# Seeding PSUM banks from ScalarE and keeping the normalised rows in channel blocks, in a two-layer convolution kernel

## The chip, the cores and the metric

The kernel runs on one core of a Trainium2 chip. The metric is the device time of one execution in microseconds; the figure compared is the median over several executions. TensorE is written PE, VectorE DVE, ScalarE ACT, GpSimd POOL, and SP is the engine that only issues transfers.

## What is computed

The input x is (8, 128, 128, 256): sample, height, width, channel. Two layers, each added to its input:

```python
x = x + L0(gn(x), ...)   # gn: group norm over 32 groups of 8 channels
x = x + L1(gn(x), ...)   # spherical-harmonic filter, 32 x 32 modes
# L0, h = h0 = f = gn(x):
g, g1 = relu(bn(dwconv3x3(h, wg))), relu(bn(dwconv3x3(h, wg1)))
gy, gx = sobel(h);  Dx, Dy = 1/(gy*gy/4+1), 1/(gx*gx/4+1)
ux = 0.5*(roll(g,1,width) - roll(g,-1,width)); vy = 0.5*(roll(g1,1,channel) - roll(g1,-1,channel))
Ax, Ay, Bx, By, E = .2*g, .2*g1, .2*Dx, .2*Dy, .2*(ux+vy);  D = 1/(1+2*Bx+2*By)
for _ in range(5):
    h, h0 = D*((1-2*Bx-2*By)*h0 - 2*E*h + (2*Bx-Ax)*roll(h,1,w) + (2*Bx+Ax)*roll(h,-1,w)
             + (2*By-Ay)*roll(h,1,c) + (2*By+Ay)*roll(h,-1,c)) + D*0.4*f, h
return relu(bn(h))
```

## The kernel before, in words

The program has six stages one after the other: statistics of x, constants (prep), **layer 0**, the spectral analysis, the mixing of modes, the synthesis. Layer 0 fills the span from about 545 to 15,860 us and is the only stage that the change touches apart from a few instructions in prep.

Layer 0 works on groups of four image rows (RG), with the width on the partitions and (row, channel) on the free axis. Each group is two **units** j of two rows (512 elements per partition): p = j mod 2 says which of the two buffers a unit uses. Each engine runs its own hand-written order, `half(j, p)`, once per unit, two per loop iteration (256 iterations). In `half(j, p)` every engine does steps 1, 2 and 3 of unit j, steps 4 and 5 of unit j-1, the coefficients of unit j+1 and the front part (transposes, convolution, Sobel) of unit j+2. I call the half with j odd (p = 1) **half A** and the one with j even (p = 0) **half B**.

- POOL (lines 535 to 557) makes the normalised rows: `norm_scaled` and `norm_shifted` (one multiply and one add on six rows into the single buffer `s6`) in half A, then `differences`; `pair_sums` and `smoothed` in half B. In between it does `old_sum` (three per unit) and `start_term`. Every one of them is a tensor_tensor with both inputs in SBUF, logged at line 490. Its order in half A: old_sum of step 4, norm_scaled, old_sum of step 5, norm_shifted, old_sum of step 3, start_term, differences.
- ACT `block_rows` (line 723, at the end of a half, for unit j+3) copies four of the six rows into `blocks4`, channels in blocks of 32. PE `turns` (864) transposes the blocks into the PSUM bank `turn`, ACT copies that to `convin`, and PE `conv` (874) does the 3x3 convolution as fp32 matmuls onto `cbank`. Its first matmul (878, bf16, through `row_pick`) puts the bias into the bank. ACT `relu` empties the bank into `ab`.
- `self_term` (894) makes b(c-1) - b(c+1) + a(w-1) - a(w+1) in `kbank` by three fp32 matmuls of 512 columns (901, 903, 905).
- DVE coefficients 1 to 8 (589): `tnewton`, `rcp`, `xy`, `one_minus_d`, two `minus_dab`, `co_self`, `co_src`; then `cross`. DVE `products` (643) multiplies h, for step 1 from `f` in SBUF and for the later steps from PSUM `h_bank`. `pm` (587) waits for ACT `v_of`, which closes ACT's chain relu, pads, square, v after the convolution.
- PE `accumulate` (925) sums the products through transposes in `sum_bank`; ACT `evacuate` copies it out, and PE `turn_back` (953) transposes it into `h_bank`.
- At the end of a unit ACT `output` (803) writes relu(bn(h)) to `out_turned` in SBUF, PE `turn_x` (961) transposes x into `turn`, and DVE `last` (668) adds the two into `x1_tile`; in half B DVE `x1_statistics` follows. SP waits for `x1_added` of the group, stores it, and then issues the loads of the next x2 and x6.

PE's order within a half (969 to 997): accumulate 1, turns h=0, self_term 0, turn_back 1, accumulate 4 (unit j-1), self_term 1 and 2, turn_back 4, **turns h=1**, accumulate 2, conv, turn_back 2, conv, accumulate 5 (j-1), sobel, turn_x, conv, shift, accumulate 3, shift, turn_back 3, conv, sobel. DVE's order (684 to 706): products 1, pm of j+1, products 4, coefficients 1 and 2, products 2, coefficients 3 to 6, products 5, coefficient 7, cross, products 3, coefficient 8, last, statistics.

## Time and profile before

| | |
|---|---|
| median of 3 runs | 19,493.54 us (19,486.03 to 19,505.28) |
| profiled execution | 19,517.08 us, span 19,515.3 us |
| PE busy | 17,887.3 us, 92% |
| PE weight load busy | 15,346.6 us, 79% |
| DVE busy | 15,530.6 us, 80% |
| ACT busy | 7,691.5 us, 39% |
| POOL busy | 6,726.3 us, 34% |
| DMA | 1,148.75 MB, mean 59 GB/s |

Busy time is the time in which an engine executes; it includes time in which an instruction is held up after it started. The shares are means over stages with different limits, so layer 0 has to be read by itself. In a timeline row an "x4" means four instructions drawn as one, and the bracket is the idle time before it and what ended it. The clock column gives the granted TensorE clock as a share of 2.4 GHz: 1.00 is 2.4 GHz and 0.50 is 1.2 GHz.

### The profile page before, as it was taken

How to read it: one execution, taken by the hardware profiler on the slowest of the kernel's cores; microseconds unless marked ns; L12 is line 12 of the kernel's file. 1: busy time of each engine (PE TensorE's matmuls, PEld its weight loads, DVE VectorE, ACT ScalarE, POOL GpSimd, SP SyncE). 2: the span in 40 equal slices, each digit the busy share in tenths (PEclk: the TensorE clock that was granted, in tenths of full speed). 3: DMA queues.
4: the chain of work that ended last, by engine and by line, in shares of the span. 5: the costliest groups of instructions: out<-in, count | busy, mean ns of one | idle time of the engine just before them, and what ended most of it. 6: DMA issues, size and time to landing. Idle time of an engine off the chain costs nothing. (4 is left out here: it accounts for less than half of the span.)

```text
span 19515.3 us, 370030 instructions
## 1 busy us (share of the span) xinstructions
PE 17887.3 (92%) x124807; PEld 15346.6 (79%) x125834; DVE 15530.6 (80%) x20080; ACT 7691.5 (39%) x14158; POOL 6726.3 (34%) x3601
## 2 busy tenths in 40 slices
PE   5899999999999999999999999999999988876888
PEld 4688888888888888888888888888888878876766
DVE  7899999999999999999999999999999951100033
ACT  0344444444444444444444444444444432200033
POOL 0344444444444444444444444444444420000011
PEclk9899999999999999999999999999999975555589
DMA  8000000000000100010000000001000012234377
GB/s 285 25 30 34 30 30 30 30 34 30 30 30 30 34 30 30 30 34 30 30 30 30 33 31 30 30 30 34 30 30 30 30 65 97 99 102 120 108 258 271
DMA packets 893718, 1148.75 MB, mean 59 GB/s; under 512 B 37952, under 2 KB 762176, under 8 KB 893376
## 3 DMA queue, kind: packets, MB, share of 16 engines
q1 hardware_dynamic: 856832, 1014.22, 16.0%
q0 software_dynamic: 36864, 134.23, 1.7%
q8 instruction: 14, 0.23, 0.0%
q14 instruction: 8, 0.07, 0.0%
HBM read 879.87 MB, written 268.44 MB: 59 GB/s over the span
## 5 line engine op out<-in xcount | busy, mean ns | idle before, releaser
L490 POOL TENSOR_TENSOR prod_old<-prod_old,co_src 128x512 f32<-128x512 f32 x1537 | 2152.9, 1401 | 4718.0 <-DVE prod_old L577 2001.1
L921 PE MATMUL sum_bank<-mats,prod_c 128*128 128x128 f32 x20504 | 2685.8, 274 | 533.1 <-DVE prod_c L577 526.5
L883 PE MATMUL cbank<-conv_w,convin 128*128 128x128 f32 x24720 | 3095.1, 275 | 54.0 <-issue 0.2
L883 PEld LDWEIGHTS cbank<-conv_w,convin 128*128 128x128 f32 x24720 | 3004.3, 192 | 39.5 <-issue 1.2
L921 PEld LDWEIGHTS sum_bank<-mats,prod_c 128*128 128x128 f32 x20504 | 2295.8, 141 | 654.4 <-DVE prod_c L577 654.4
L921 PE MATMUL sum_bank<-mats,prod_w 128*128 128x128 f32 x20504 | 2716.1, 276 | 18.1
L577 DVE TENSOR_TENSOR prod_c<-co_cross,h_bank 128x1020 f32<-128x1020 f32 (+1 forms) x4100 | 2629.2, 683 | 0.0
L577 DVE TENSOR_TENSOR prod_w<-co_cross,h_bank 128x1024 f32<-128x1024 f32 x2050 | 2492.1, 1216 | 0.0
L921 PEld LDWEIGHTS sum_bank<-mats,prod_w 128*128 128x128 f32 x20504 | 2318.3, 142 | 139.1 <-DVE prod_w L577 139.1
L801 ACT COPY h_turned<-sum_bank 128x512 f32<-128x512 f32 x2051 | 1202.6, 586 | 3099.9 <-PE sum_bank L921 3099.9
L490 POOL TENSOR_TENSOR s<-x,norm_scale 128x1536 f32<-128x1536 f32 x258 | 891.3, 3455 | 2483.9 <-DMA x<-in_x 2010.2
L958 PEld LDWEIGHTS h_bank<-mats,h_turned 128*128 128x128 f32 x8204 | 968.1, 141 | 872.9 <-ACT h_turned L801 451.5
L921 PE MATMUL sum_bank<-mats,prod_self 128*128 128x128 f32 x10252 | 1559.6, 275 | 0.0
L577 DVE TENSOR_TENSOR prod_self<-co_self,h_bank 128x512 f32<-128x512 f32 x2050 | 1399.0, 682 | 0.0
L1232 POOL DMA_DIRECT2D y<-sy_out x256 | 192.9, 753 | 3475.1 <-DVE sy_out L1326 3456.2
L958 PE MATMUL h_bank<-mats,h_turned 128*128 128x128 f32 x8204 | 1247.8, 275 | 0.0
L921 PEld LDWEIGHTS sum_bank<-mats,prod_self 128*128 128x128 f32 x10252 | 1219.4, 143 | 0.0
L577 DVE TENSOR_TENSOR co_cross<-xy,minus_dab 128x1024 f32<-128x1024 f32 x1028 | 1211.8, 1221 | 0.0
L1172 PE MATMUL obank<-spec,wl 128*128 x4096 | 890.9, 377 | 319.8 <-DMA wl<-in_L_conv_weights 305.5
L490 POOL TENSOR_TENSOR row_pair<-s 128x1280 f32<-128x1280 f32 x258 | 756.2, 2931 | 1235.2 <-DVE pm L580 1235.2
L1172 PEld LDWEIGHTS obank<-spec,wl 128*128 128x128 f32 x4096 | 889.3, 310 | 321.4 <-issue 321.4
L807 ACT ACTIVATE out_turned<-sum_bank,out_affine 128x256 f32<-128x256 f32 x1024 | 522.7, 560 | 1514.4 <-PE sum_bank L921 1514.4
(153 smaller groups left out, 31825.9 us busy)
## 6 DMA issues: line engine op xcount, KB each, us to landing
x<-in_x SPq DMA_DIRECT2D x514, 512.0 KB, 4.3
stat_rows<-in_x SPq DMA_DIRECT2D x256, 512.0 KB, 5.0
x_scratch<-x_tile SPq DMA_DIRECT2D x256, 512.0 KB, 2.8
an_rows<-x_scratch SPq DMA_DIRECT2D x256, 512.0 KB, 3.6
wl<-in_L_conv_weights SPq DMA_DIRECT2D x16, 8192.0 KB, 55.0
sy_rows<-x_scratch SPq DMA_DIRECT2D x256, 512.0 KB, 6.1
y<-sy_out POOLq DMA_DIRECT2D x256, 512.0 KB, 6.8
x<-in_x SPq DMA_DIRECT2D x516, 128.0 KB, 3.8
```

The source lines that it names most:

```text
L490: nc.gpsimd.tensor_tensor(out, a, b, op).then_inc(done, 1)
L577: nc.vector.tensor_tensor(out, a, b, op).then_inc(done, 1)
L801: nc.scalar.copy(h_turned[p][:], sum_bank[p][:]).then_inc(evacuated[p], 1)
L807: nc.scalar.activation(out_turned[:, h], sum_bank[p][:, h], ACT.Relu, scale=out_affine[:, 0, h:h + 1], bias=out_affine[:, 1, h:h + 1]).the ...
L883: mm = nc.tensor.matmul(cbank[:, :, :, g4 * CB:(g4 + 1) * CB], convin[:, g, dx:dx + P], conv_w[:, g, dx], start=False, stop=(g4 == NB_ // ...
L921: mm = nc.tensor.matmul(bank[:, h, r], tile[:, r, h * HALF:(h + 1) * HALF], mat(through), is_transpose=True, start=(start and h == 0 and r ...
L958: mm = nc.tensor.transpose(h_bank[p][:, r, h * HALF:(h + 1) * HALF], h_turned[p][:, h, r], mat("eye"))
L1172: mm = nc.tensor.matmul(obank[l][c][:, m].rearrange("p s b -> p (s b)"), wl[i][:, :, l, 2 * m + c], part, start=True, stop=True)
L1232: pool.dma_start(y_rows[:, bass.ds((t * NR + i) * RG, RG), :], out[i][:]).then_inc(stored[i], 16)
```

## The change

- The bias is no longer a matmul. ACT copies it (now fp32) into `cbank` (`bias_seed`, two per half), and the convolution's matmuls add onto it. One matmul ahead of the loop opens the bank.
- The third matmul of `self_term` is gone. ACT copies b(c-1) into `kbank` (`self_seed`, one per half), and two matmuls add onto it.
- ACT `output` writes the rectified sum into `turn` and PE `turn_x` transposes x onto it; `turn_x` now waits for `output`. DVE `last` is gone, and ACT `x1_copy` takes the sum to `x1_tile`.
- `s6` is kept as (channel block, row, 32 channels). ACT `block_rows` and `blocks4` are gone: PE `turns` reads `s6` itself. POOL writes and reads `s6` in runs of 32 elements. `norm_scaled` now waits for PE `turned` in place of ACT `blocks_ready`.

```diff
-            conv_bias = sb("conv_bias", [P, 2, 2, 2, HALF], BF16)
-            row_pick = sb("row_pick", [P, P], BF16)
+            conv_bias = sb("conv_bias", [P, 2, 2, 2, HALF])
...
-            s6 = sb("s6", [P, RG + 2, NLON])
+            s6 = sb("s6", [P, NB_, RG + 2, CB])
...
-            blocks4 = sb("blocks4", [P, NB_, 4, CB])
...
-            out_turned = sb("out_turned", turned_shape)
...
+            def rows_of(lo, hi):
+                return s6[:, :, lo:hi].rearrange("p g r c -> p r g c")
+            def by_block(ap):
+                return ap.rearrange("p r (g c) -> p r g c", c=CB)
...
-                    pool.wait_ge(S["blocks_ready"], n * 2)
+                    pool.wait_ge(S["turned"], n * 4)
                     pool.wait_ge(S["f_ready"], n * 2)
                     pool.wait_ge(S["norm_step"], n * NORM)
-                    tt(s6[:], x6[:], norm_scale[:, bass.ds(sample, 1), :].broadcast_to((P, RG + 2, NLON)), ALU.mult, S["norm_step"])
+                    tt(rows_of(0, RG + 2), by_block(x6[:]), by_block(norm_scale[:, bass.ds(sample, 1), :].broadcast_to((P, RG + 2, NLON))),
+                       ALU.mult, S["norm_step"])
...
-                    tt(s6[:], s6[:], norm_bias[:, bass.ds(sample, 1), :].broadcast_to((P, RG + 2, NLON)), ALU.add, S["norm_step"])
+                    tt(rows_of(0, RG + 2), rows_of(0, RG + 2), by_block(norm_bias[:, bass.ds(sample, 1), :].broadcast_to((P, RG + 2, NLON))),
+                       ALU.add, S["norm_step"])
...
-                    tt(row_diff[:], s6[:, 2:RG + 2], s6[:, 0:RG], ALU.subtract, S["norm_step"])
+                    tt(by_block(row_diff[:]), rows_of(2, RG + 2), rows_of(0, RG), ALU.subtract, S["norm_step"])
...
-                    tt(row_pair[:], s6[:, 0:RG + 1], s6[:, 1:RG + 2], ALU.add, S["norm_step"])
+                    tt(by_block(row_pair[:]), rows_of(0, RG + 1), rows_of(1, RG + 2), ALU.add, S["norm_step"])
...
-                def last(j, p):
-                    if p == 0:
-                        dve.wait_ge(S["x1_stored"], pair_of(j) * 16)
-                    dve.wait_ge(out_ready[p], pair_of(j) * 2 + 2)
-                    dve.wait_ge(S["x_turned"], j + 1)
-                    tt(x1_tile[:, :, UR * p:UR * (p + 1)], out_turned[:], turn[:].rearrange("c (h r) w -> c h r w", h=2),
-                       ALU.add, S["x1_added"])
...
-                        last(j - 1, o)
...
-                def block_rows(j, q):
-                    act.wait_ge(S["norm_step"], norm_count(j, 2))
-                    act.wait_ge(S["turned"], j * 2)
-                    nc.scalar.copy(blocks4[:], s6[:, UR * q:UR * q + 4].rearrange("p r (g c) -> p g r c", c=CB)) \
-                        .then_inc(S["blocks_ready"], 1)
...
-                    nc.scalar.copy(f[q][:], s6[:, 1 + UR * q:1 + UR * (q + 1)]).then_inc(S["f_ready"], 1)
+                    nc.scalar.copy(by_block(f[q][:]), rows_of(1 + UR * q, 1 + UR * (q + 1))).then_inc(S["f_ready"], 1)
...
+                def bias_seed(j, h):
+                    act.wait_ge(S["cbank_open"], 1)
+                    act.wait_ge(S["relu_done"], j * 2 + h)
+                    nc.scalar.copy(cbank[:], conv_bias[:, h]).then_inc(S["bias_set"], 1)
+                def self_seed(j, q):
+                    act.wait_ge(S["pads_ab"], j * 2 + 2)
+                    act.wait_ge(S["shifted_ready"], j * 2)
+                    nc.scalar.copy(kbank[:], ab[:, 1, UR * q:UR * (q + 1), 0:NLON]).then_inc(S["self_seeded"], 1)
+                def x1_copy(j, p):
+                    if p == 0:
+                        act.wait_ge(S["x1_stored"], pair_of(j) * 16)
+                        act.wait_ge(S["x1_stats"], pair_of(j) * 2)
+                    act.wait_ge(S["x_turned"], j + 1)
+                    nc.scalar.copy(x1_tile[:, :, UR * p:UR * (p + 1)], turn[:].rearrange("c (h r) w -> c h r w", h=2)).then_inc(S["x1_added"], 1)
...
                 def output(j, p):
                     act.wait_ge(accumulated[p], pair_of(j) * STEPS + STEPS)
-                    act.wait_ge(S["x1_added"], j)
+                    act.wait_ge(S["convin_ready"], j * 2 + 8)
                     for h in range(2):
-                        nc.scalar.activation(out_turned[:, h], sum_bank[p][:, h], ACT.Relu, scale=out_affine[:, 0, h:h + 1],
+                        nc.scalar.activation(turn[:, UR * h:UR * (h + 1)], sum_bank[p][:, h], ACT.Relu, scale=out_affine[:, 0, h:h + 1],
                                              bias=out_affine[:, 1, h:h + 1]).then_inc(out_ready[p], 1)
...
                     evacuate(j, p, 2)
                     old_coefficient(j + 1, o)
                     relu(j + 2, p, 0)
+                    bias_seed(j + 2, 1)
                     if previous:
                         output(j - 1, o)
                     square(j + 2, p, 0)
                     shifted(j + 1, o, 0)
                     evacuate(j, p, 3)
                     shifted(j + 1, o, 1)
+                    if previous:
+                        x1_copy(j - 1, o)
                     relu(j + 2, p, 1)
+                    bias_seed(j + 3, 0)
                     pads_ab(j + 2, p)
+                    self_seed(j + 2, p)
                     square(j + 2, p, 1)
                     v_of(j + 2, p)
-                    block_rows(j + 3, o)
...
-                def turns(j, h):
-                    pe.wait_ge(S["blocks_ready"], j + 1)
+                def turns(j, q, h):
+                    pe.wait_ge(S["norm_step"], norm_count(j, 2))
                     pe.wait_ge(S["convin_ready"], j * 2 + h)
                     if not (isinstance(j, int) and j < 4):
                         pe.wait_ge(S["x1_added"], j - 3)
                     for g in range(4):
-                        mm = nc.tensor.transpose(turn[:, g], blocks4[:, 4 * h + g].rearrange("p r c -> p (r c)"), mat("eye"))
+                        mm = nc.tensor.matmul(turn[:, g], s6[:, 4 * h + g, UR * q:UR * q + 4].rearrange("p r c -> p (r c)"), mat("eye"),
+                                              is_transpose=True, start=(g == 0), stop=True, skip_group_check=True)
                     mm.then_inc(S["turned"], 1)
...
                 def conv(j, h, blocks=range(NB_ // 2)):
                     if 0 in blocks:
                         pe.wait_ge(S["convin_ready"], j * 2 + h + 1)
-                        pe.wait_ge(S["relu_done"], j * 2 + h)
-                        nc.tensor.matmul(cbank[:].rearrange("p k r c -> p (k r c)"), row_pick[:],
-                                         conv_bias[:, h].rearrange("p k r c -> p (k r c)"), start=True, stop=False, skip_group_check=True)
+                        pe.wait_ge(S["bias_set"], j * 2 + h + 1)
...
-                def self_term(j, q, parts=range(3)):
+                def self_term(j, q, parts=range(3), seeded=True):
 
                     a, b = ab[:, 0, UR * q:UR * (q + 1)], ab[:, 1, UR * q:UR * (q + 1)]
                     if 0 in parts:
                         pe.wait_ge(S["pads_ab"], j * 2 + 2)
                         pe.wait_ge(S["relu_done"], j * 2 + 2)
-                        pe.wait_ge(S["shifted_ready"], j * 2)
-                        nc.tensor.matmul(kbank[:], mat("prev_minus_next"), a[:, :, inner], start=True, stop=False)
+                        if seeded:
+                            pe.wait_ge(S["self_seeded"], j)
+                        nc.tensor.matmul(kbank[:], mat("prev_minus_next"), a[:, :, inner], start=not seeded, stop=False, skip_group_check=True)
                     if 1 in parts:
-                        nc.tensor.matmul(kbank[:], mat("minus_eye"), b[:, :, 2:NLON + 2], start=False, stop=False)
-                    if 2 in parts:
-                        nc.tensor.matmul(kbank[:], mat("eye"), b[:, :, 0:NLON], start=False, stop=True).then_inc(S["self_done"], 1)
+                        mm = nc.tensor.matmul(kbank[:], mat("minus_eye"), b[:, :, 2:NLON + 2], start=False, stop=seeded, skip_group_check=True)
+                        if not seeded:
+                            mm = nc.tensor.matmul(kbank[:], mat("eye"), b[:, :, 0:NLON], start=False, stop=True, skip_group_check=True)
+                        mm.then_inc(S["self_done"], 1)
...
                 def turn_x(j, p):
                     pe.wait_ge(S["x2_loaded"], pair_of(j) * 16 + 16)
-                    pe.wait_ge(S["convin_ready"], j * 2 + 8)
+                    pe.wait_ge(out_ready[p], pair_of(j) * 2 + 2)
                     for h in range(2):
                         for r in range(UR):
-                            mm = nc.tensor.transpose(turn[:, UR * h + r], x2[:, UR * p + r, h * HALF:(h + 1) * HALF], mat("eye"))
+                            mm = nc.tensor.matmul(turn[:, UR * h + r], x2[:, UR * p + r, h * HALF:(h + 1) * HALF], mat("eye"),
+                                                  is_transpose=True, start=False, stop=True, skip_group_check=True)
                     mm.then_inc(S["x_turned"], 1)
...
                     if previous:
                         accumulate(j - 1, o, 4)
-                    self_term(j + 1, o, (1, 2))
+                    self_term(j + 1, o, (1,))
                     if previous:
                         turn_back(j - 1, o, 4)
-                    turns(j + 2, 1)
+                    turns(j + 2, p, 1)
                     accumulate(j, p, 2)
...
+                nc.tensor.matmul(cbank[:].rearrange("p k r c -> p (k r c)"), mat("eye"), conv_bias[:, 0].rearrange("p k r c -> p (k r c)"),
+                                 start=True, stop=True).then_inc(S["cbank_open"], 1)
```

## Rows read from the trace of the kernel before

**Rows 1.** Stretches, layer 0: stretch, length, busy of five engines, clock, DMA.
```profile
2000.00:15000.00 13000.00, 12482.96 (x91857) 10597.73 (x92730) 12447.04 (x15749) 5878.36 (x10937) 5553.37 (x2843) 0.99 0.09 31
```

**Rows 2.** Timeline of PE: start, length (us), engine, line, operation, [idle before, releaser].
```profile
8008.30 0.60 PE L921 MATMUL sum_bank<-mats,co_start 128*128 128x128 f32 x4
...
8026.90 1.09 PE L921 MATMUL sum_bank<-mats,prod_c 128*128 128x128 f32 x8 [1.66 <-DVE prod_c L577]
...
8039.26 0.60 PE L921 MATMUL sum_bank<-mats,co_start 128*128 128x128 f32 x4
...
8066.45 1.02 PE L891 MATMUL sbank<-row_smooth,mats 128*128 128x512 f32 x2
8067.31 0.60 PE L921 MATMUL sum_bank<-mats,co_start 128*128 128x128 f32 x4
...
8069.95 0.63 PE L871 MATMUL turn<-mats,blocks 128*128 128x128 f32 x4
...
8076.49 0.60 PE L871 MATMUL turn<-mats,blocks 128*128 128x128 f32 x4
```

**Rows 3.** Timeline of ACT around the same half.
```profile
8029.60 1.02 ACT L807 ACTIVATE out_turned<-sum_bank,out_affine 128x256 f32<-128x256 f32 x2 [3.70 <-PE sum_bank L921]
...
8064.84 0.59 ACT L797 COPY co_cross<-kbank 128x512 f32<-128x512 f32 x1 [0.28 <-PE kbank L915]
8066.65 0.60 ACT L758 ACTIVATE ab<-cbank 128x512 f32<-128x512 f32 x1 [1.23 <-PE cbank L883]
...
8068.14 0.63 ACT L776 ACTIVATE v<-q 128x512 f32<-128x512 f32 x1
8068.68 1.03 ACT L726 COPY blocks<-s 128x1024 f32<-128x1024 f32 x1
```

**Rows 4.** Timeline of DVE.
```profile
8052.03 1.29 DVE L580 SCALAR_TENSOR_TENSOR minus_dab<-one_minus_d,ab 128x512 f32<-128x512 f32 x2
...
8063.28 0.69 DVE L577 TENSOR_TENSOR x_tile<-out_turned,turn 128x512 f32<-128x512 f32 x1
...
8065.32 1.28 DVE L577 TENSOR_TENSOR prod_c<-co_cross,f 128x1020 f32<-128x1020 f32 x2
...
8068.91 0.69 DVE L580 SCALAR_TENSOR_TENSOR pm<-q,v 128x512 f32<-128x512 f32 x1 [0.58 <-ACT v L776]
...
8073.04 2.92 DVE L580 SCALAR_TENSOR_TENSOR tnewton<-pm,rcp 128x512 f32<-128x512 f32 x1
...
8080.12 2.50 DVE L580 SCALAR_TENSOR_TENSOR xy<-q,rcp 128x1024 f32<-128x1024 f32 x1
```

**Rows 5.** Timeline of POOL.
```profile
8035.17 1.65 POOL L490 TENSOR_TENSOR prod_old<-prod_old,co_src 128x512 f32<-128x512 f32 x1 [0.99 <-DVE prod_old L577]
...
8071.95 3.46 POOL L490 TENSOR_TENSOR s<-x,norm_scale 128x1536 f32<-128x1536 f32 x1 [7.46 <-DMA x<-in_x]
8076.85 1.28 POOL L490 TENSOR_TENSOR prod_old<-prod_old,co_src 128x512 f32<-128x512 f32 x1 [1.44 <-DVE rcp L580]
8078.08 3.46 POOL L490 TENSOR_TENSOR s<-s,norm_bias 128x1536 f32<-128x1536 f32 x1
```

**Rows 6.** Timeline of PE in the first pass, where the bias matmul is recorded.
```profile
575.12 0.38 PE L878 MATMUL cbank<-conv_bias,row_pick 128*128 128x512 bf16 x1 [0.78 <-ACT ab L758]
575.33 2.84 PE L883 MATMUL cbank<-conv_w,convin 128*128 128x128 f32 x24
```

**Rows 7.** PE groups of 2,000 to 15,000 us: count, busy us, mean ns, idle before.
```profile
L921 PE MATMUL sum_bank<-mats,prod_c 128*128 128x128 f32 x17496 | 2291.8, 274 | 455.8 <-DVE prod_c L577 450.6
...
L905 PE MATMUL kbank<-ab,mats 128*128 128x512 f32 x874 | 446.3, 592 | 0.0
```

**Rows 8.** PE after idle time, and a stretch of 20 us with its granted clock.
```profile
617.16 1.12 PE L871 MATMUL turn<-mats,blocks 128*128 128x128 f32 x4 [7.13 <-ACT blocks L726]
...
15755.32 1.82 PE L921 MATMUL sum_bank<-mats,prod_w 128*128 128x128 f32 x8
...
15740.00:15760.00 20.00, 17.82 (x122) 15.04 (x122) 19.77 (x24) 7.13 (x14) 11.19 (x6) 0.91 0.00 0
```

More of the change, by code:

```diff
@@ L8 @@
 F32 = mybir.dt.float32
-BF16 = mybir.dt.bfloat16
 ALU = mybir.AluOpType
@@ L855, in _ @@
                         shifted(0, 0, 1)
-                block_rows(2, 0)
+                    else:
+                        self_seed(1, 1)
+                bias_seed(2, 0)
                 half(0, 0, 1, previous=False)
```

36 lines of the change are left out of this document (13 added, 23 removed).

## The prediction

> **What bounds the kernel now.** I read the table of stretches first, then the groups of PE with their idle time, then the timelines of one loop iteration side by side. In layer 0 PE and DVE are each busy 96% of the time, ACT 45%, POOL 43%, at a clock of 0.99 [rows 1]. Two records per half of the matmul at line 905 are 437 halves in 13,000 us [rows 7], 29.75 us a half, 59.5 an iteration. So no single engine sets the time: the two full ones hand over to each other. Where, the timelines tell. In the iteration shown half A takes 30.96 us and half B 28.05 [rows 2]. Half B is PE's own work, without a gap. Half A is 2.9 longer, because PE stands before products 5 (the wait of 1.66 us at 8026.90) and, less, before products 2; over the stretch 455.8 us [rows 7]. From there PE runs through half B to the end of the convolution (8066.45); ACT goes relu, pads, square, v; DVE waits for v and starts pm at 8068.91 [rows 3, 4]; from pm DVE is without a pause up to products 5 of the next half A. That circle is the loop's length. Two of its steps in half A are not work: tnewton takes 2.92 us and xy 2.50 [rows 4], and each ends 0.55 and 1.08 us after a POOL instruction does (8071.95 + 3.46 = 8075.41; 8078.08 + 3.46 = 8081.54) [rows 5]. Their own length is 0.69 (pm, same shape) and about 1.2. A DVE instruction with both inputs in SBUF stands still while POOL works; products from PSUM beside the same POOL rows keep their length.
>
> The Trainium skill, SBUF — State Buffer, section Who interferes with whom, states this as a lock held for a whole instruction, and that issue order decides who blocks. By that rule the change, which moves POOL's instructions, has to be judged by where they land; the rows above agree.
>
> Below, T = 0 is the start of PE's half A (8067.31 in the trace) and all times are from there.
>
> **What is taken away.** PE loses one fp32 matmul of 512 columns, 0.86 us start to start (8066.45 to 8067.31, same shape [rows 2]), and two bias matmuls of 0.21 (575.12 to 575.33 [rows 6]): 1.29 us a half. DVE loses `last`, 0.6 of 0.69 [rows 4]. ACT loses the blocks copy, 1.03 [rows 3]. If all of PE's 1.29 counted, 512 halves would give 660 us. It does not, for four reasons.
>
> **One: turn_x waits for output.** ACT's two relus end 3.72 us after PE's prod_c of step 5 started (8030.62 against 8026.90 [rows 2, 3]). PE is at turn_x after 1.13 + 0.93 + 0.44 for the products and 0.86 for Sobel, 3.36. PE stalls some 0.4 us a half, and all of its later queue with it. No row shows ACT writing to PSUM; the nearest are its copies out of PSUM, 0.59, so I leave the length as it is. If it were 0.1 shorter each, 50 us in all. The Trainium skill, ScalarE: Activation LUTs, section Step-by-step: what each stage is for, calls PSUM the faster destination of an ACT instruction; no row here shows it. By it the stall would be a little under 0.4.
>
> **Two: v comes later.** Between relu and v ACT now has two more copies. Start to start one takes 0.54 (8068.14 to 8068.68 [rows 3]); self_seed also waits for the pads, 0.1. So pm, which waited for v already, moves from T + 1.60 (8068.91) to T + 2.77. It is on the circle. ACT has room elsewhere, but not here; x1_copy fits into the 1.23 us of idle time before relu [rows 3].
>
> **Three: the statistics wait for x1_copy.** ACT comes to it after the second shift, 8064.84 + 0.48, and is done at T - 1.4. DVE's two statistics (1.2 together) and then products 1 of half A follow at T - 0.1, where they stood at 8065.32 = T - 2.0 [rows 4]. PE's accumulate 1 needs all of products 1 and ends at 3.9, not 2.64 (8069.95 [rows 2]): 1.3 later, every half A.
>
> **Four, the largest: norm_scaled waits for PE.** The old wait asked for block_rows of unit 2n-1, done by ACT at the end of half B; POOL started at T + 4.64 (8071.95), held by its load [rows 5]. The new wait, turned >= 4n, asks for both `turns` of that unit, and the second stands in the same half A, behind accumulate 4. It ran at T + 9.18 (8076.49 [rows 2]); minus the 0.86 of line 905, plus the 1.3 of reason three, 9.6; with its own length POOL is released at 10.3. The load is no longer what is waited for: x1_copy triggers it 2 us later than `last` did (8063.28 + 0.69), so it lands near 6.6.
>
> Queued behind norm_scaled on POOL are old_sum of step 5 (1.25) and norm_shifted (3.46): 8.2 us of POOL work, which used to lie partly beside tnewton and products 2. DVE walks: pm 2.9, products 4 from 3.5 (3.53 long: 8069.52 to 8073.04), tnewton 7.0 at its own length, rcp, products 2 from 8.3, xy wanted at 11.9. Now xy, one_minus_d and both minus_dab, all with two inputs from SBUF, meet all of it: norm_scaled ends at 13.8; xy to 14.8; old_sum to 16.1; one_minus_d to 16.8; norm_shifted to 20.2; minus_dab 1.21 (8052.03 on [rows 4]) to 21.4; products 5, first part 1.28, to 22.7. If POOL's three pass without a break the end is 22.8. That POOL does get in between two of DVE's, and waits for one that runs, is seen at 8035.17: 1.65 instead of 1.28 [rows 5], behind co_src.
>
> Without waits PE comes to prod_c of step 5 at 15.95 (the 28.05 of half B less the 12.1 that follow there), less 0.86 and 0.21, plus 1.3: 16.2. It stands 6.5 us instead of 1.7. The rest of half A took 12.36 (8026.90 to 8039.26), less 0.21 for a bias, plus 0.4 for turn_x: 12.6. **Half A: 35.3.**
>
> **Half B.** pm at 2.77, products 4, rcp to 8.2, products 2, xy at 11.8, held 0.3 by row_smooth, products 5 from 15.2, first part done at 16.5. PE would be there at 14.9 and waits 1.6. 16.5 + 12.6 = **29.1**, against 28.05 now. The pair: 64.4 against 59.0 in the iteration shown.
>
> **The clock.** After an idle time of 7.13 us four transposes took 1.12 us where they take 0.63 [rows 8, 2]: 1.2 GHz, the lower of PE's two levels. In a stretch of layer 0 with a wait of 1.67 us the granted clock was 0.91 over 20 us, that is 3.6 us at the lower level, half of it, 1.8, lost, and prod_w took 1.82 instead of 1.09 [rows 8]. This happens now in some iterations only (mean 59.5, not 59.0). With 6.5 us idle in every half A I take it every time, right after the wait, where PE is the path: + 1.8. That makes 66.2. TensorE: Matmul & The Clock Gate, section HAM oscillation — how this bites in real kernels, in the Trainium skill describes the same pattern, and by it the clock is lost in every iteration.
>
> **Sum.** (66.2 - 59.5) x 256 = 1,715 us. Prep loses a dozen small DVE instructions, about 10. 19,517 + 1,705 = 21,222 for the profiled execution, which stands 24 us above the median of the runs: **21,200**. POOL's strided rows I cost at nothing, since the trace shows none: the multiply with a broadcast input and the plain add, 3.46 both [rows 5], say only that a zero step is free. Below nothing has no reason; above, runs of 32 could cost up to half as much again, which in half A is 3.5 us a pair, 900 us.
>
> **Rivals.**
> - *The clock holds.* Everything else as above, 64.4 + 0.2: 20,800. For it: 1.67 us of idle often did no harm. Chance 0.17.
> - *DVE keeps the port.* DVE's waiting instructions go first at each boundary and POOL only after minus_dab. Then xy 13.8, products 5 at 16.9, prod_c at 18.2, half A 30.9, pair 60.2 with some clock loss 60.7: 19,800. Against it: the gap of 0.14 us between one_minus_d and minus_dab and the row at 8035.17. 0.12.
> - *The other side: the late norm_scaled frees DVE.* It no longer holds tnewton (2.2 us now), and if DVE's four instructions from xy on get through ahead of it, the first part of products 5 is done at 16.4, both halves take 29.0, and the pair 58.0 with the clock held: (59.5 - 58.0) x 256 = 384 less, 19,100. It decides at the point where xy starts before norm_scaled; I have them at 11.9 and 10.3, so DVE would have to be 1.6 us earlier or PE's `turns` as much later, which the 1.3 of reason three, if it were larger, could do. 0.09.
> - *POOL is slower on runs of 32.* Half as much again: 22,100. 0.10.
> - *The change does not do what it says*, as where the sums in PSUM need the bank opened again: no effect on the time. 0.02, without a time of its own.
>
> **Chances.** The forecast has 0.50. The range goes from 19,750 to 22,000: it takes in the two cheaper rivals and most of the way to the slow one, and leaves out the faster side. A difference under 0.2% (39 us) can't be told from no change. Faster 0.09 is that rival; same 0.03 is the lower edge of the one in which DVE keeps the port, with the last rival; slower 0.88.
>
> **What would show it.** POOL's s<-x rows waiting for PE turn, not for DMA, and starting some 10 us into half A; xy and minus_dab as the stretched DVE rows and tnewton at 0.69; PE's idle before prod_c at 5 to 7 us once an iteration; granted clock near 0.95 in layer 0; pm waiting 1 us or more for v; statistics waiting for ACT. I am wrong if tnewton is still the long one, if PE's longest wait in layer 0 stays under 3 us, or if s rows of POOL differ from 3.46.

## The result, and the profile after

| | before | after |
|---|---|---|
| median | 19,492.92 us (4 runs) | 21,201.96 us (4 runs, 21,199.39 to 21,203.47) |
| ratio | | 1.0876, 95% interval 1.0857 to 1.0895 |
| span of the profiled execution | 19,515.3 us | 21,197.7 us |

The change costs 1,709 us. The stretch of layer 0 that [rows 1] shows for the kernel before (PE, PE weight load, DVE, ACT and POOL busy, then the granted clock) now reads:

```profile
2000.00:15000.00 13000.00, 11381.42 (x81955) 9526.27 (x81955) 11591.14 (x13791) 5802.91 (x11034) 5257.86 (x2561) 0.95 0.08 28
```

PE and DVE were busy 96% of it, each; now it is 88 and 89%. The groups count 788 `output` activations, two to a half, so 394 halves, 33.0 us each: a pair takes 65.99 us where it took 59.5. (65.99 - 59.5) x 256 = 1,661 us, nearly all of the loss; outside the loop little is left to explain.

PE's timeline of one half A, from T = 8036.32 to 8072.73, 36.41 us, the start of the half B before it, and two rows of the next half A:

```profile
8007.22 0.60 PE L926 MATMUL sum_bank<-mats,co_start 128*128 128x128 f32 x4
...
8036.32 0.60 PE L926 MATMUL sum_bank<-mats,co_start 128*128 128x128 f32 x4
...
8040.27 0.60 PE L875 MATMUL turn<-mats,s 128*128 128x128 f32 x4
...
8045.95 0.60 PE L875 MATMUL turn<-mats,s 128*128 128x128 f32 x4
...
8052.72 0.66 PE L926 MATMUL sum_bank<-mats,prod_old 128*128 128x128 f32 x4 [0.43 <-POOL prod_old L482]
8058.90 1.97 PE L926 MATMUL sum_bank<-mats,prod_c 128*128 128x128 f32 x8 [5.52 <-DVE prod_c L571]
8060.66 1.62 PE L926 MATMUL sum_bank<-mats,prod_w 128*128 128x128 f32 x8
...
8062.55 1.02 PE L894 MATMUL sbank<-row_diff,mats 128*128 128x512 f32 x2
8063.88 0.66 PE L971 MATMUL turn<-mats,x 128*128 128x128 f32 x4 [0.31 <-ACT turn L804]
...
8072.73 0.60 PE L926 MATMUL sum_bank<-mats,co_start 128*128 128x128 f32 x4
...
8124.41 1.97 PE L926 MATMUL sum_bank<-mats,prod_c 128*128 128x128 f32 x8 [5.52 <-DVE prod_c L571]
...
8139.07 0.60 PE L926 MATMUL sum_bank<-mats,co_start 128*128 128x128 f32 x4
```

The wait of 1.66 us before products 5 [rows 2] has become 5.52 us, and the matmuls behind it run slow: prod_w takes 1.62 us, not 1.09. The iteration shown is the shortest kind: three lengths follow each other through the stretch, with a half A of 36.41, 37.25 (8101.82 to 8139.07) and 37.04 us (8168.16 to 8205.20) and the same half B of 29.1; the mean half A is 36.90. POOL's and DVE's timelines of the same half A say why:

```profile
8047.02 3.44 POOL L482 TENSOR_TENSOR s<-x,norm_scale 128x1536 f32<-128x1536 f32 x1 [13.45 <-PE turn L875]
8050.42 2.25 POOL L482 TENSOR_TENSOR prod_old<-prod_old,co_src 128x512 f32<-128x512 f32 x1
8052.64 3.85 POOL L482 TENSOR_TENSOR s<-s,norm_bias 128x1536 f32<-128x1536 f32 x1
```

```profile
8035.07 1.29 DVE L665 BATCH_NORM_STATS2 stats<-x_tile 128x512 f32 x2 [2.64 <-ACT x_tile L749]
...
8039.20 0.69 DVE L574 SCALAR_TENSOR_TENSOR pm<-q,v 128x512 f32<-128x512 f32 x1
...
8043.33 0.68 DVE L574 SCALAR_TENSOR_TENSOR tnewton<-pm,rcp 128x512 f32<-128x512 f32 x1
...
8048.18 3.37 DVE L574 SCALAR_TENSOR_TENSOR xy<-q,rcp 128x1024 f32<-128x1024 f32 x1
8051.58 1.64 DVE L571 TENSOR_TENSOR one_minus_d<-xy 128x512 f32<-128x512 f32 x1
8053.35 4.29 DVE L574 SCALAR_TENSOR_TENSOR minus_dab<-one_minus_d,ab 128x512 f32<-128x512 f32 x2
```

POOL's norm_scaled starts at T + 10.70, not T + 4.64 [rows 5], released by PE's second `turns`. tnewton, which POOL used to hold to 2.92 us [rows 4], has its own 0.68. Instead the two engines take turns: norm_scaled ends (8050.46), xy ends 1.09 us later, old_sum ends (8052.67), one_minus_d ends 0.55 later, norm_shifted ends (8056.49), and only then the two minus_dab get through, 4.29 us where they need 1.29 [rows 4]. This is not one iteration's accident: minus_dab averages 1,436 ns over the 788 instructions of the stretch (689 in the kernel before).

The waits of the stretch: who waits for whom, us in total, times, longest.

```profile
POOL s L482 <- PE turn L875: 2651.1, 197, 13.5
...
PE sum_bank L926 <- DVE prod_c L571: 1377.9, 591, 5.5
...
DVE pm L574 <- ACT v L773: 558.5, 197, 2.8
DVE stats L665 <- ACT x_tile L749: 518.7, 197, 2.6
```

Each is there 197 times, once a pair (prod_c three times); before, PE's whole wait before prod_c was 455.8 us [rows 7]. The granted clock, as in [rows 8], over the 20 us that take in the wait, and over two stretches of 1 us inside the wait:

```profile
8040.00:8060.00 20.00, 14.05 (x109) 12.45 (x108) 19.80 (x20) 7.74 (x14) 11.45 (x5) 0.88 0.08 27
...
8054.00:8055.00 1.00, 0.00 (x0) 0.00 (x0) 1.00 (x1) 0.91 (x3) 1.00 (x1) 1.00 0.00 0
8055.00:8056.00 1.00, 0.00 (x0) 0.00 (x0) 1.00 (x1) 0.57 (x1) 1.00 (x1) 0.51 0.00 0
```

So the clock fell while PE still waited. It was back at 1.00 from 8062 on.

### The profile page after: what moved, and what is told of

The parts are those of the page before. It is cut to its first block and busy times, and to the rows that moved or that the text cites. A ratio compares the mean times of both kernels' runs of the same rounds, so it can differ in the third digit from the quotient of the medians.

```text
span 21197.7 us, 368736 instructions
## 1 busy us (share of the span) xinstructions
PE 18071.8 (85%) x123780; PEld 15327.0 (72%) x123780; DVE 16020.7 (76%) x19553; ACT 8355.2 (39%) x15699; POOL 7059.5 (33%) x3601
## 5 line engine op out<-in xcount | busy, mean ns | idle before, releaser
L926 PE MATMUL sum_bank<-mats,prod_c 128*128 128x128 f32 x20504 | 2939.5, 290 | 1793.2 <-DVE prod_c L571 1793.2
L926 PEld LDWEIGHTS sum_bank<-mats,prod_c 128*128 128x128 f32 x20504 | 2453.0, 149 | 2034.0 <-DVE prod_c L571 2034.0
L482 POOL TENSOR_TENSOR prod_old<-prod_old,co_src 128x512 f32<-128x512 f32 x1537 | 2401.2, 1562 | 3975.4 <-DVE prod_old L571 2165.7
L926 PE MATMUL sum_bank<-mats,prod_w 128*128 128x128 f32 x20504 | 2915.4, 289 | 69.6 <-DVE prod_w L571 52.1
L886 PEld LDWEIGHTS cbank<-conv_w,convin 128*128 128x128 f32 x24720 | 2926.2, 192 | 10.1 <-issue 10.1
L926 PEld LDWEIGHTS sum_bank<-mats,prod_w 128*128 128x128 f32 x20504 | 2469.4, 149 | 279.4 <-DVE prod_w L571 251.9
L804 ACT ACTIVATE turn<-sum_bank,out_affine 128x256 f32<-128x256 f32 x1024 | 508.3, 533 | 2663.7 <-PE sum_bank L926 2663.7
L574 DVE SCALAR_TENSOR_TENSOR minus_dab<-one_minus_d,ab 128x512 f32<-128x512 f32 x1028 | 1431.7, 1433 | 67.1
L571 DVE TENSOR_TENSOR prod_old<-co_old,h_bank 128x512 f32<-128x512 f32 x1538 | 1045.0, 679 | 312.4 <-PE sum_bank L926 312.4
L574 DVE SCALAR_TENSOR_TENSOR xy<-q,rcp 128x1024 f32<-128x1024 f32 x514 | 1226.8, 2387 | 0.0
```

The source lines that it names most:

```text
L482: nc.gpsimd.tensor_tensor(out, a, b, op).then_inc(done, 1)
L571: nc.vector.tensor_tensor(out, a, b, op).then_inc(done, 1)
L574: nc.vector.scalar_tensor_tensor(out=out, in0=a, scalar=c, in1=b, op0=op0, op1=op1, **kw).then_inc(done, 1)
L804: nc.scalar.activation(turn[:, UR * h:UR * (h + 1)], sum_bank[p][:, h], ACT.Relu, scale=out_affine[:, 0, h:h + 1], bias=out_affine[:, 1, h ...
L886: mm = nc.tensor.matmul(cbank[:, :, :, g4 * CB:(g4 + 1) * CB], convin[:, g, dx:dx + P], conv_w[:, g, dx], start=False, stop=(g4 == NB_ // ...
L926: mm = nc.tensor.matmul(bank[:, h, r], tile[:, r, h * HALF:(h + 1) * HALF], mat(through), is_transpose=True, start=(start and h == 0 and r ...
```

## The experiments

My theory was that the new wait of norm_scaled is the largest part, that the late x1_copy, the two copies ahead of v and the clock each add about a microsecond a pair, and that without them the change would gain. The rivals: that seeding a bank costs in itself, and that the removed matmuls were hidden anyway. The kernel before was run again beside each group of experiments and took 19,491 to 19,522 us; each ratio is to that run, and a difference of some 30 us between experiments of different groups means nothing.

### 1. The new wait alone, on the kernel before

```diff
                     pool.wait_ge(S["blocks_ready"], n * 2)
+                    pool.wait_ge(S["turned"], n * 4)
```

> The kernel before, with one wait added: norm_scaled also waits for turned >= 4n, as in the changed kernel. Nothing else differs. Theory (the gate makes POOL's norm rows collide with DVE's xy, one_minus_d and minus_dab): norm_scaled starts at T + 9.9, xy wanted at T + 10.6 is held, the first part of products 5 is done near T + 22.3 instead of T + 18.6, the clock falls after the wait, pair 64 us instead of 59.5, 20,700 us (20,500 to 20,900). Rival (the gate is harmless or frees tnewton, and the loss of the changed kernel comes from the copies on ACT): 19,300 to 19,600.

Measured: 20,903.0 us against 19,522 for the kernel before on that chip, ratio 1.0706 (1.0685 to 1.0727). One added line is worth 1,381 us: 81% of what the whole change costs. POOL and DVE in its half A, which starts at 8034.36:

```profile
8044.52 3.45 POOL L490 TENSOR_TENSOR s<-x,norm_scale 128x1536 f32<-128x1536 f32 x1 [12.98 <-PE turn L872]
8047.93 2.26 POOL L490 TENSOR_TENSOR prod_old<-prod_old,co_src 128x512 f32<-128x512 f32 x1
8050.15 3.87 POOL L490 TENSOR_TENSOR s<-s,norm_bias 128x1536 f32<-128x1536 f32 x1
```

```profile
8044.94 4.12 DVE L581 SCALAR_TENSOR_TENSOR xy<-q,rcp 128x1024 f32<-128x1024 f32 x1
8049.09 1.64 DVE L578 TENSOR_TENSOR one_minus_d<-xy 128x512 f32<-128x512 f32 x1
8050.86 4.30 DVE L581 SCALAR_TENSOR_TENSOR minus_dab<-one_minus_d,ab 128x512 f32<-128x512 f32 x2
```

The same alternation as in the changed kernel. DVE asked for xy 0.42 us after POOL had begun, so nearly the whole of norm_scaled lay on it. The total came out 200 us above the figure that I gave, 3 us beyond the end of its range. The clock was priced too low: the first part of products 5 was done at T + 22.06, where I had 22.3, but from prod_c to the end of the half PE took 14.75 us (8056.42 to 8071.17), 2.39 more than the 12.36 of the kernel before [rows 2].

### 2. The blocks copy back, everything else of the change kept

`s6` is in rows again, ACT copies the blocks, and the wait is the old one.

```diff
-                    pool.wait_ge(S["turned"], n * 4)
+                    pool.wait_ge(S["blocks_ready"], n * 2)
...
                     v_of(j + 2, p)
+                    block_rows(j + 3, o)
```

> The changed kernel with block_rows, blocks4 and the row layout of s6 put back, so norm_scaled waits for ACT again; the seeds, the output into PSUM and x1_copy stay. Theory: norm_scaled is then held by its load, which x1_copy triggers 2 us later than DVE's last did, starts at about T + 6.6, holds tnewton to T + 10.1 and xy to T + 16; pair 63 us, 20,400 (20,100 to 20,700), so the gate is worth some 800 us and the rest of the 1,709 comes from the copies on ACT. Rival (the gate is all of it): under 19,600.

Measured: 20,345.21 us, ratio 1.0421 (1.0401 to 1.0442), as expected. So 857 us of the loss go with the block layout and its wait, and about 850 are left for the work in PSUM, ACT's new copies and their places. Alone (experiment 1) the wait costs 1,381: the parts overlap. POOL now waits for the load, T = 8034.77:

```profile
8041.79 3.97 POOL L483 TENSOR_TENSOR s<-x,norm_scale 128x1536 f32<-128x1536 f32 x1 [9.78 <-DMA x<-in_x]
```

It starts at T + 7.0. My account is that the late x1_copy holds the store and the load behind it; in experiment 6, where x1_copy comes early, norm_scaled no longer waits for the load and starts at T + 4.88.

### 3 and 4. The two orders on ScalarE, one at a time

Experiment 3, on the changed kernel, puts x1_copy behind the first square; experiment 4 puts the two seeds behind v:

```diff
                     square(j + 2, p, 0)
+                    if previous:
+                        x1_copy(j - 1, o)
...
-                    if previous:
-                        x1_copy(j - 1, o)
```

```diff
-                    bias_seed(j + 3, 0)
                     pads_ab(j + 2, p)
-                    self_seed(j + 2, p)
                     square(j + 2, p, 1)
                     v_of(j + 2, p)
+                    self_seed(j + 2, p)
+                    bias_seed(j + 3, 0)
```

> The changed kernel with x1_copy moved on ACT from behind the second shift to behind the first square, into idle time. Theory: DVE's statistics no longer wait (2.6 us each half B), products 1 start earlier, accumulate 1 of half A ends 1.3 us earlier, PE's turns and with them norm_scaled too; half A 1.2 us shorter, 20,900 (20,800 to 21,000). Rival (the statistics wait is hidden, since pm waits for v anyway): 21,200.

> The changed kernel with self_seed and the second bias_seed moved behind v on ACT. Theory: pm's wait for v shortens by 1.1 us; half B gains about 1.0, half A nothing, since there pm follows products 1 and these are late by the statistics; 20,930 (20,850 to 21,050). Rival (the copies ahead of v are on the path in both halves): 20,650. Rival (not on the path): 21,200.

Measured: 20,904.47 and 20,904.23 us, both ratio 1.0706 (1.0685 to 1.0727), each 298 us less than the changed kernel. 298 / 256 = 1.16 us a pair: what [rows 3] gave for two more copies ahead of v (1.17), and a little less than the 1.3 of the late statistics. Each edit shortens one half only. In experiment 4 half B takes 27.96 us (8008.81 to 8036.77) and half A stays, since its pm follows the late products 1 and not v; in experiment 3 half A takes 35.77 us (8038.21 to 8073.98) and half B stays.

### 5. PE kept busy in its long wait

```diff
+                        if k == STEPS and p == 0:
+                            for _ in range(5):
+                                nc.tensor.matmul(bank[:].rearrange("c h r w -> c (h r w)"), mat("eye"),
+                                                 mats[:, 0:4, :].rearrange("p a b -> p (a b)"), start=True, stop=True, skip_group_check=True)
                         pe.wait_ge(old_summed[p], pair_of(j) * 3 + k - 2)
```

> The changed kernel with five fp32 matmuls of 512 columns into the sum bank ahead of accumulate 5 of half A. They are overwritten by the next transposes and only fill 4.3 us of PE's wait. Theory (the fallen clock after that wait is on the path and cost 1.3 to 1.8 us a pair): granted clock back near 1.00, 20,850 (20,750 to 20,950). Rival (the slow rows lie beside other work): 21,200 at a clock near 1.00.

Measured: 20,915.34 us, ratio 1.0731 (1.0710 to 1.0752), 287 us less than without the idle matmuls. The stretch of layer 0:

```profile
2000.00:15000.00 13000.00, 12138.41 (x85379) 9785.30 (x85378) 11788.34 (x14031) 5898.66 (x11224) 5359.72 (x2606) 0.99 0.09 28
```

The granted clock is back at 0.99 from 0.95. The 287 us are 1.1 us a pair, but they are not the whole price of the clock, as two rows of a half A show:

```profile
8058.81 1.09 PE L926 MATMUL sum_bank<-mats,prod_c 128*128 128x128 f32 x8 [1.90 <-DVE prod_c L571]
...
8071.48 0.60 PE L926 MATMUL sum_bank<-mats,co_start 128*128 128x128 f32 x4
```

From prod_c to the end of the half PE takes 12.67 us, turn_x's stall in it and no clock lost. This holds in two of three iterations; in the third it takes 14.09 us (8187.56 to 8201.65), so there the clock still falls. The mean over the stretch is 13.15 us here and 14.26 in the changed kernel. Against 12.67, the fallen clock costs the changed kernel 1.6 us a pair. I had said 1.8 in the prediction.

### 6. Experiments 2, 3 and 4 in one kernel

The end of ScalarE's half is then:

```diff
                     v_of(j + 2, p)
+                    self_seed(j + 2, p)
+                    bias_seed(j + 3, 0)
+                    block_rows(j + 3, o)
```

> The changed kernel with all three edits: block_rows back (as e2), x1_copy early (as e3), the two seeds behind v (as e4). Theory: norm_scaled's load is triggered early and lands before pm, so POOL starts at T + 2.5 and is done before tnewton; only xy is held by norm_shifted, products 5 ready at T + 16.3; half A 29.0, half B 28.0, pair 57: 18,850 (18,700 to 19,100), below both kernels. Rival (the three edits only add up singly, 20,345 less 300 and 300, since POOL's collision stays): 19,700.

Measured: 20,000.09 us, ratio 1.0262 (1.0242 to 1.0283). This is a miss by 1,150 us, and the one that taught most: with all the known delays out the kernel was still slower than before. The rival's 19,700 was 300 us too low as well. Two rows of half A (T = 7997.22) show what I had overlooked; PE's comes in half B too, 0.90 us at 8033.67:

```profile
8000.90 0.63 PE L885 MATMUL turn<-mats,blocks 128*128 128x128 f32 x4 [0.89 <-ACT blocks L711]
```

```profile
8002.10 3.45 POOL L483 TENSOR_TENSOR s<-x,norm_scale 128x1536 f32<-128x1536 f32 x1 [7.63 <-ACT f L719]
```

The seeds, moved behind v, now stood ahead of block_rows, for which PE's first `turns` waits, and ahead of f_copy, for which norm_scaled waits. A copy on an engine that is only half busy had been moved from one waiter to two others.

### 7 and 8. The wait kept, POOL's order changed

In experiment 7, on the changed kernel, norm_scaled and norm_shifted come last in half A, behind `cross`; differences, pair_sums and smoothed go to half B. Experiment 8 adds the orders of 3 and 4 and puts turn_x behind the next convolution blocks.

```diff
                         pool.wait_ge(S["cross_done"], (j + 1) * 2 + 2)
-                        differences(n)
+                        norm_scaled(n, sample)
+                        norm_shifted(n, sample)
```

> The changed kernel, gate and all, with POOL's order changed: norm_scaled and norm_shifted after cross at the end of half A, differences, pair_sums and smoothed in half B. Theory (what costs is where POOL's rows meet DVE's, not that norm_scaled waits for turns): xy, one_minus_d and minus_dab of half A at their own length, half A 29.0, half B 29.8 with xy held 0.8 by pair_sums, pair 59: 19,400 (19,250 to 19,600). Rival (the gate costs because the rows come late for the next unit): 21,000 or more.

> e7 with x1_copy early, the seeds behind v, and turn_x behind the first half of the convolution on PE, so that output is waited for no more. Theory: pm at T + 1.7 in both halves, products 5 ready at T + 15.3 in half A and 16.0 in half B, products 1 of half B late by 1.2 behind norm_shifted; pair 57: 18,850 (18,600 to 19,100). Rival (DVE, with 25.9 us of its own a half and what POOL holds it, becomes the bound): 19,300.

Measured: 19,854.64 us, ratio 1.0189 (1.0169 to 1.0209), and 19,742.58 us, ratio 1.0131 (1.0111 to 1.0151). With the wait in place, where POOL's long work falls is worth 1,347 us. Both totals missed, by 455 and 893 us, and so did experiment 8's rival, by 443. DVE's group of co_cross in experiment 8:

```profile
L569 DVE TENSOR_TENSOR co_cross<-xy,minus_dab 128x1024 f32<-128x1024 f32 x862 | 1317.9, 1568 | 0.0
```

One row of its timeline:

```profile
8025.66 5.62 DVE L569 TENSOR_TENSOR prod_c<-co_cross,f 128x1020 f32<-128x1020 f32 x2
```

The hold was not removed, it moved: co_cross averages 1,568 ns (1,218 in the changed kernel), co_src 991 (683), and the first products of the next unit, which read `f` from SBUF, stand up to 5.62 us for 1.28. DVE was busy 12,599.62 of 13,000 us. Behind these late products PE stands 2.27 us at the start of the next half A (8031.33), and there the clock falls: prod_w takes 1.97 us at 8033.07. I had priced only the operations from xy to minus_dab, not those that the new place would meet.

### 9. Blocks first on ScalarE

On the kernel of experiment 6:

```diff
                     reciprocal(j + 1)
+                    bias_seed(j + 2, 0)
...
                     v_of(j + 2, p)
-                    self_seed(j + 2, p)
-                    bias_seed(j + 3, 0)
                     block_rows(j + 3, o)
+                    self_seed(j + 2, p)
```

> All parts of the change in PSUM stay (bias and self term seeded by ScalarE, output written into turn, last gone); the blocks copy is back, x1_copy stands after the first square, and now block_rows comes right after v, self_seed behind it, and the next unit's bias_seed only after the reciprocal. The run before this one with the seeds ahead of block_rows took 20,000 us. There the transposes of PE stood 0.9 us for the blocks copy in both halves, DVE stood 0.97 us before prod_old behind that, and norm_scaled started 0.5 us later behind f_copy. Theory (the excess was ScalarE's order, and PE's 1.29 us a half were taken from a place where PE waits anyway): half B 28.1 us, half A some 1.1 shorter than 32.8, pair 59.8 to 60.2, total 19,600 us (19,450 to 19,750); PE's wait for prod_c of step 5 stays near 1.9 us in half A. Rival 1 (seeding itself costs, wherever the copies stand): within 100 us of 20,000. Rival 2 (the removed 1.29 us of PE a half pay as soon as no copy is in the way): 57.2 a pair, 18,900.

Measured: 19,556.95 us, ratio 1.0024 (1.0014 to 1.0033), 443 us less than experiment 6 and inside the range. The order of the copies was the excess, and both rivals fall. PE in its half A (8026.58 to 8057.69):

```profile
8045.02 1.09 PE L935 MATMUL sum_bank<-mats,prod_c 128*128 128x128 f32 x8 [1.88 <-DVE prod_c L572]
...
8048.85 0.66 PE L980 MATMUL turn<-mats,x 128*128 128x128 f32 x4 [0.31 <-ACT turn L811]
...
8057.69 0.60 PE L935 MATMUL sum_bank<-mats,co_start 128*128 128x128 f32 x4
```

The wait before prod_c is the one that the theory kept; the one at turn_x was next.

### 10 and 11. turn_x later, and PE kept busy again

```diff
+                    conv(j + 2, 1, (0, 1))
                     if previous:
                         turn_x(j - 1, o)
-                    conv(j + 2, 1, (0, 1))
```

> As the kernel with block_rows first, and turn_x stands behind the first two of the last four convolution blocks instead of ahead of them. Theory: the stall of 0.31 us at turn_x goes in half B (in half A the slow clock had hidden it), 0.3 to 0.6 us a pair, 80 to 150 us less than the kernel with block_rows first: 19,500. x1_copy then comes 1.3 us later and the store with it, which touches nothing that norm_scaled needs before 4.6 us into half A. Rival: x1_copy, later in ScalarE's queue, holds the shift copy and so accumulate 3: within 50 us of the kernel with block_rows first, or slower.

> As the kernel with turn_x later, with two extra fp32 matmuls of 512 columns (1.7 us) on PE ahead of products 5 of half A, in the 1.9 us in which PE waits; their results are overwritten. Theory: the granted clock no longer falls there (before, prod_w took 1.59 us in place of 1.09, and prod_self and sbank were stretched too, together about 1.6 us in half A). That gives back up to 1.5 us a pair where it happened in every iteration, 250 to 350 us less than the same kernel without them: 19,200, which would beat the kernel before by 1 to 2%. Rival: the clock loss is not on the path, as DVE's 17 us from pm to products 5 and its port holds set the loop: within 60 us of the kernel without them.

Measured: 19,164.26 us, ratio 0.9822 (0.9809 to 0.9836), and 19,165.02 us, ratio 0.9820 (0.9807 to 0.9834). Experiment 10 beats the kernel before by 1.8%. Its expectation missed all the same: it had 80 to 150 us less than experiment 9, and 393 were gained. PE in experiment 10, one half B (7985.72 to 8013.18) and one half A (to 8043.76):

```profile
7985.72 0.60 PE L935 MATMUL sum_bank<-mats,co_start 128*128 128x128 f32 x4
...
8001.04 1.09 PE L935 MATMUL sum_bank<-mats,prod_c 128*128 128x128 f32 x8 [0.19 <-DVE prod_c L572]
...
8005.73 0.60 PE L980 MATMUL turn<-mats,x 128*128 128x128 f32 x4
...
8013.18 0.60 PE L935 MATMUL sum_bank<-mats,co_start 128*128 128x128 f32 x4
...
8031.61 1.09 PE L935 MATMUL sum_bank<-mats,prod_c 128*128 128x128 f32 x8 [1.87 <-DVE prod_c L572]
...
8043.76 0.60 PE L935 MATMUL sum_bank<-mats,co_start 128*128 128x128 f32 x4
```

Halves of 27.46 and 30.58 us, 58.04 the pair, which is also the mean of the stretch (448 halves by pm's row, below); before 28.05 and 30.96 [rows 2]. From prod_c to the end of the half takes 12.15 us, against 12.67 in experiment 9 (8045.02 to 8057.69): turn_x's stall had cost 0.52 us in each half. Twice that and 256 pairs are 266 of the 393 us gained over experiment 9. The rest is the clock, 1.00 in layer 0 and not 0.99 (prod_w's mean fell from 280 to 275 ns). In experiment 9 some 84 of the 219 halves A of the stretch took about 14.0 us from prod_c on and not 12.67 (one: 8163.23 to 8177.20, with prod_w at 1.97); in experiment 10 one of 224 did. 1.3 x 84 / 219 x 256 is 128 us. Why the clock falls less often without the stall was not tried by itself.

```profile
L575 DVE SCALAR_TENSOR_TENSOR pm<-q,v 128x512 f32<-128x512 f32 x448 | 310.2, 692 | 372.4 <-ACT v L780 372.4
```

PE's group of prod_c in experiment 10, and in experiment 11:

```profile
L935 PE MATMUL sum_bank<-mats,prod_c 128*128 128x128 f32 x17920 | 2359.8, 275 | 677.7 <-DVE prod_c L572 677.7
```

```profile
L935 PE MATMUL sum_bank<-mats,prod_c 128*128 128x128 f32 x17920 | 2359.9, 275 | 290.4 <-DVE prod_c L572 279.0
```

Experiment 11 filled PE's wait: its total fell from 677.7 to 290.4 us and the time did not move. The rival was right: the clock was not being lost there any more, and filling the idle time gave nothing.

### 12. turn_x later on the kernel before

The same edit as in 10, nothing else of the change.

> The kernel before with one edit: turn_x stands behind the first two of the last four convolution blocks. In the kernel before, turn_x waits for nothing (0.86 us start to start behind Sobel) and the next convolution matmul follows 0.65 us later, of which 0.44 is turn_x and 0.21 the bias matmul of the second half. Theory (the gain of the kernel with turn_x later is the change's own work in PSUM, once no copy is in the way): the same time as before, within 0.3%, since there is no stall to remove; 19,510 us (19,450 to 19,560). Rival (the later turn_x itself is what made that kernel 1.8% faster, and would do so without the change): 19,160 to 19,300.

Measured: 19,495.60 us against 19,497.59, ratio 0.9999 (0.9990 to 1.0008). Without the change there is no stall to remove, so the 1.8% of experiment 10 belongs to the work moved into PSUM, with ACT's copies in the places that experiment 9 gave them.

## Why the prediction was right, and where it was off

The forecast of 21,200 us stands beside 21,202. That it meets to 2 us is luck; the account behind it is good to some 50. The pair was forecast at 66.2 us and took 65.99, which makes the loop's loss 54 us too large, 1,715 against 1,661. The rest of the program lost some 20 us where a gain of 10 was forecast, and the profiled execution of the changed kernel stands 3 us below the median, where 24 above was taken over from the kernel before. These errors cancel. Step by step, with what the trace of after and the runs say:

- **One, turn_x waits for output.** It does, and it was undersized: 0.31 us is the idle time shown, but Sobel to turn_x takes 1.33 us in place of 0.86, and with turn_x itself a little longer the price is 0.52 us a half, not 0.4. ACT's two relus into PSUM took 0.99 us together and 1.02 before, as good as the same. Where the clock is low longest, as before the turn_x at 8130.28, there is no stall.
- **Two, v comes later.** 298 us by experiment 4, all of it in half B, where pm starts 2.63 us into the half (8009.85) after a wait for v; forecast 2.77. In half A the forecast has the wrong cause: pm starts at T + 2.88, but without a wait for v. It follows products 1, which are late by reason three. The list of waits has pm waiting for v once a pair, not twice.
- **Three, the statistics wait for x1_copy.** They wait 2.64 us, products 1 start at T - 0.05 (forecast - 0.1), accumulate 1 ends at 3.95 (3.9). Experiment 3: 298 us.
- **Four, norm_scaled waits for PE.** Start T + 10.70 (10.3), xy ends at 15.23 (14.8), one_minus_d at 16.9 (16.8), norm_shifted at 20.2 (20.2), minus_dab at 21.3 (21.4), PE's prod_c at 22.58 (22.7). This is the alternation that the prediction built from one gap of 0.14 us and one row of 1.65 us [rows 5], and experiment 1 shows it by itself. Not foreseen: PE's own 0.43 us before prod_old, as old_sum comes late too. It cost nothing more, since PE then waits for prod_c anyway.
- **Half B.** 29.10 us in this iteration (8007.22 to 8036.32), forecast 29.1.
- **The clock.** 1.8 us a pair forecast, 1.6 by experiment 5. The size was near, the manner was not as forecast: the prediction has the clock low right after the wait, but it fell during the wait. How long the low clock lasts behind the wait differs between iterations. From prod_c to the end the half takes 13.83 us (8058.90 to 8072.73), then 14.66 (8124.41 to 8139.07), then 14.46 (8190.74 to 8205.20), where experiment 10 takes 12.15. The mean of the stretch, 14.26, is 2.1 more; the forecast had 0.4 and 1.8. The mean half A is 36.90 us, forecast 35.3 + 1.8 = 37.1.
- **POOL's runs of 32 at nothing.** Shown for the rows below: 3,451 ns for s<-x (3.46 us before), and 2,360 for row_diff (2.37, 8031.81 in the trace of before). The rival with a slower POOL falls. The prediction also said that it is wrong if POOL's s rows differ from 3.46 us. One does: norm_shifted takes 3.85 us. That is DVE's doing and not the layout's, as experiment 1, with `s6` in plain rows, has 3.87.

```profile
L482 POOL TENSOR_TENSOR s<-x,norm_scale 128x1536 f32<-128x1536 f32 x197 | 679.8, 3451 | 2651.1 <-PE turn L875 2651.1
...
L482 POOL TENSOR_TENSOR row_diff<-s 128x1024 f32<-128x1024 f32 x197 | 464.9, 2360 | 753.6 <-PE sbank L894 753.6
```

- **The rivals.** "The clock holds" is nearly what experiment 5 made, 20,915 us against the 20,800 worked out; where it keeps the clock, a pair takes 64.36 us (8007.12 to 8071.48), and the rival has 64.4. "DVE keeps the port" falls by the alternation. "The late norm_scaled frees DVE" did not happen: xy began 1.16 us after norm_scaled.

On the Trainium skill: SBUF — State Buffer, section Who interferes with whom, has one engine block the other for a whole instruction. The trace agrees: xy ends 1.09 us after POOL's row does, close to the 1.2 it needs by itself. TensorE: Matmul & The Clock Gate, section HAM oscillation — how this bites in real kernels, has the clock fall in every iteration of a loop with long waits; the changed kernel agrees, with a wait of 5.5 us in each iteration and in none of the 197 halves A the 12.67 us that prod_c to the end takes at full clock.

What the prediction did not ask is what the change is worth without its delays. It put a ceiling of 660 us on it and the best version gives 347. In half B PE reaches prod_c of step 5 after 15.32 us, not 16.00 (from 8039.26 [rows 2] to this row of the kernel before; the prediction's 15.95 was worked out, not read):

```profile
8055.26 1.04 PE L921 MATMUL sum_bank<-mats,prod_c 128*128 128x128 f32 x8
```

Of the 1.07 us of matmuls removed ahead of it (0.86 and a bias), 0.68 count; then PE waits 0.19 us for DVE's products 5. Behind prod_c half B gains nothing, as DVE's products now set PE's pace there (12.14 us, 12.05 before). In half A the removed matmuls fall where PE waits for DVE anyway, and only the second bias behind prod_c, 0.21 us (12.36 to 12.15), and 0.17 of an earlier norm_scaled count. These sum to 1.0 us in this iteration; the mean of all pairs fell by 1.46 (59.50 to 58.04). Most of the other 0.4 is the clock: in the kernel before, 38 of the 219 halves A of the stretch took 14.0 us from prod_c on and not 12.36, which is 0.29 us a pair, and experiment 10 has one such half. The means of the part of half A ahead of prod_c differ by 0.30 us (18.73 to 18.43), not 0.17. The expectations of experiments 6 to 8 missed for the same reason, and all three were too fast: they took the delays that I knew out of a sum, and did not walk the other queues for what the moved instructions would meet.

## What to carry to other kernels

Before a matmul is replaced by a copy on a half-idle engine, list who waits for each instruction behind the copy in that engine's queue: here two copies of 0.6 us cost 298 us ahead of v (experiment 4), and 443 us in another kernel ahead of the blocks copy (experiments 6 and 9), which both went when they stood behind. When a buffer copy is removed, ask what its early release had allowed: here POOL could refill its single buffer 5.5 us sooner (8044.52 - 8034.36 = 10.16 in experiment 1 against 4.64), and losing that cost 1,381 us, four times what the best version gained. And where two engines share a port, the price of moving one's work is set by which of the other's instructions it will meet, so walk the whole loop, not the stretch that is being repaired. Before a term is called mis-sized, look at more than one iteration: the one shown here was the shortest of three kinds.

## What the runs showed of the hardware that I had not expected

- With POOL's instructions back to back and DVE's all needing two inputs from SBUF, neither engine keeps the port: one instruction of each alternates, in both kernels with the wait. POOL's rows are then stretched as well, old_sum to 2.25 us and norm_shifted to 3.85, where they take 1.28 and 3.46 [rows 5].
- A wait of 1.87 us before prod_c in every half A went with a clock of 1.00 in experiment 10. In experiment 6, with a wait of the same 1.87 us, the matmuls behind it ran slow in 114 of 212 halves A (prod_w 1.59 us at 8017.29), and in the kernel before, with 1.66 us, in 38 of 219. In these runs the length of one wait did not tell whether the clock falls.
- With a wait of 5.5 us the clock fell during the wait in each of three iterations in a row, and the low clock reached 2.9, 5.7 and 4.2 us past the start of prod_c. The three lengths of a pair, 65.5, 66.3 and 66.1 us, make up the whole stretch, 66 of each.
- ACT's copies into PSUM take 590 ns, one from SBUF to SBUF 622. The Trainium skill, ScalarE: Activation LUTs, section Step-by-step: what each stage is for, calls PSUM the faster destination; the groups of the changed kernel agree, by 32 ns.

```profile
L712 ACT COPY f<-s 128x512 f32<-128x512 f32 x394 | 245.1, 622 | 0.0
L742 ACT COPY kbank<-ab 128x512 f32<-128x512 f32 x394 | 232.6, 590 | 12.5
```
